# One block for the slot plan and the first projection, and the side tables cleared from ScalarE's queue

**Profiler page.** The page is one execution under the profiler, slowest core; times in us unless marked ns, Lnnn a source line. Parts: engine busy times, 40 slices in busy tenths (PEclk is TensorE's granted clock), DMA queues, the critical chain, the costliest instruction groups (busy, mean ns, idle before and its releaser), DMA issues. The chain is left out here.

```text
span 14248.6 us, 262806 instructions
## 1 busy us (share of the span) xinstructions
PE 9778.3 (69%) x50542; PEld 8212.0 (58%) x50543; DVE 9408.0 (66%) x33123; ACT 4372.9 (31%) x11434; POOL 9271.1 (65%) x8716
## 2 busy tenths in 40 slices
PE   3566665698777775444444454569999999990897
PEld 1555555545666665344444444457777777770786
DVE  4667677766555555555555555568777778788898
ACT  2111111242000000211111111246666666661673
POOL 2777777203777775688888888537777777771113
PEclk9888888897555555666666666789999999995998
DMA  5444444254333333555555555545555555551995
GB/s 185 124 127 129 128 128 128 83 202 158 106 107 107 104 107 101 83 70 70 70 70 70 69 70 70 115 134 145 146 145 145 145 145 146 145 146 54 248 239 141
DMA packets 2084145, 1747.51 MB, mean 123 GB/s; under 512 B 655256, under 2 KB 1809529, under 8 KB 2069371
## 3 DMA queue, kind: packets, MB, share of 16 engines
q0 software_dynamic: 485696, 722.14, 25.3%
q1 hardware_dynamic: 1534906, 965.68, 24.2%
q10 hardware_dynamic: 63360, 57.70, 1.4%
HBM read 1280.80 MB, written 525.27 MB: 127 GB/s over the span
## 5 line engine op out<-in xcount | busy, mean ns | idle before, releaser
L1465 POOL DMA_INDIRECT scratch_side<-e_sums,e_index x1760 | 2771.9, 1575 | 549.1 <-issue 524.9
L1182 POOL DMA_INDIRECT e_msg<-scratch_hw,e_gidx x1760 | 1676.1, 952 | 1322.5 <-ACT e_gidx L1220 786.5
L580 POOL DMA_INDIRECT e_kv<-scratch_kv,e_gidx x1760 | 1734.3, 985 | 690.2 <-issue 510.3
L1960 POOL DMA_INDIRECT e_skv<-scratch_skv,e_gidx x1760 | 1751.8, 995 | 647.7 <-issue 546.9
L1480 PE MATMUL e_ps_j<-e_same,e_collect 128*128 128x128 f32 x3520 | 896.4, 435 | 1795.2 <-DVE e_same L1531 1795.2
L1480 PEld LDWEIGHTS e_ps_j<-e_same,e_collect 128*128 128x128 f32 x3520 | 767.3, 321 | 1915.1 <-DVE e_same L1531 1673.1
L1997 PE MATMUL e_ps_h<-l_kvq,e_spread 128*128 x3520 | 1508.1, 510 | 106.7 <-issue 60.5
L1210 PE MATMUL e_ps_a<-e_msg,e_collect 128*128 128x128 f32 x3520 | 904.0, 438 | 650.3 <-issue 358.4
L614 PE MATMUL e_ps_a<-e_vals,e_collect 128*128 128x152 f32 x3520 | 666.5, 340 | 890.6 <-DVE e_vals L701 887.4
L1210 PEld LDWEIGHTS e_ps_a<-e_msg,e_collect 128*128 128x128 f32 x3520 | 785.3, 328 | 685.1 <-issue 393.6
L614 PEld LDWEIGHTS e_ps_a<-e_vals,e_collect 128*128 128x128 f32 x3520 | 552.9, 217 | 1003.4 <-issue 523.9
(11 more groups left out here) (334 smaller groups left out, 23275.0 us busy)
## 6 DMA issues: line engine op xcount, KB each, us to landing
e_srow<-scratch_srcrow SPq DMA_DIRECT2D x440, 256.0 KB, 3.4
scratch_v<-e_vo SPq DMA_DIRECT2D x440, 256.0 KB
s_vin<-scratch_v SPq DMA_DIRECT2D x440, 256.0 KB, 4.2
scratch_hw<-m_hw SPq DMA_DIRECT2D x98, 1024.0 KB, 4.2
e_attr<-scratch_attr SPq DMA_DIRECT2D x1760, 34.0 KB
scratch_attr<-in_attr SPq DMA_DIRECT2D x68, 832.0 KB
e_dlr<-scratch_dlrow SPq DMA_DIRECT2D x440, 128.0 KB, 3.2
e_dlr<-scratch_dlrow ACTq DMA_DIRECT2D x440, 128.0 KB, 3.1
```

The source lines that it names most:

```text
L580: pool.indirect_dma_start(out=kv[:, b % KB, u, :], out_offset=None, in_=dram.kv, in_offset=bass.IndirectOffsetOnAxis(ap=gidx[:, b // KB, b ...
L1182: pool.indirect_dma_start(out=msg[:, b % KB, u, :], out_offset=None, in_=dram.hw, in_offset=bass.IndirectOffsetOnAxis(ap=gidx[:, b // KB, ...
L1465: pool.indirect_dma_start(out=dram.side[u], out_offset=bass.IndirectOffsetOnAxis(ap=index[:, b % KB, u:u + 1], axis=0), in_=sums[:, b % KB ...
L1960: pool.indirect_dma_start(out=skv[:, b % B3, u, :], out_offset=None, in_=dram.skv, in_offset=bass.IndirectOffsetOnAxis(ap=gidx[:, b // B3, ...
```

**Timings so far.**

| | us |
|---|---|
| median of 3 executions | 14250.11 (14238.89 to 14253.34) |
| the profiled execution | 14250.64 |
| its span in the profile | 14248.6 |
| first instruction of the plan | 30.58 |
| first instruction of the projection | 180.93 |
| first instruction of the edge loop | 354.72 |

**Reference program.**

```python
h = jnp.maximum(_layernorm(x, axis=-1), 0.0)
Q = (h @ Wq.T).reshape(N, N_HEADS, D_HEAD)
K = (h @ Wk.T).reshape(N, N_HEADS, D_HEAD)
V = (h @ Wv.T).reshape(N, N_HEADS, D_HEAD)
score = jnp.einsum('ehd,ehd->eh', K[src], Q[dst]) / np.sqrt(D_HEAD).astype(np.float32)
s = jnp.exp(jnp.clip(score, -5.0, 5.0))[:, :, None]
wV = jax.ops.segment_sum(V[src] * s, dst, num_segments=N)
...
side_embed = jax.ops.segment_sum(w[:, None] * x[col], row, num_segments=n)
```

**Change tried.**

`plan_slots` and `clear_tables` are gone as functions, and their work is in one block with the projection, `plan_and_project`. The plan's first part (until the slot table is stored) comes ahead of the steps. From step 2 on, every third step ends with the placing of a chunk; its conversion comes four steps later, its stores one step after that, its transposes six steps and its copies on ScalarE seven steps after the placing. The clears are issued by ScalarE, one at the end of each of the steps 6 to 41. The plan's large tiles lie in `nodes`, which is free until the edge loop; its mask is no longer double-buffered, and the placing ends with one more wait.

```diff
-def plan_slots(nc, keep, dram, src, dst, etype, eweight):
...
-def project_qkv(nc, keep, dram, x, wqkv, q, zero):
+def plan_and_project(nc, keep, dram, x, wqkv, q, nodes, zero):
 
     ctx = ExitStack()
-    st = Stage(nc, ctx, "qkv")
+    st, pl = Stage(nc, ctx, "qkv"), Stage(nc, ctx, "plan")
     HT = NW // 2
+    B = range(2)
+    src, dst, etype, eweight = dram.src, dram.dst, dram.et, dram.ew
     with ctx:
...
+        room = [nodes[:, k * NT:(k + 1) * NT] for k in range(6)]
+        drow, jump, mask, prod = room[0].bitcast(I32), room[1], room[2], room[3]
+        row = nodes[:, 4 * NT:6 * NT].rearrange("p (j t) -> p j t", j=2)
...
+        ps_s = pl.ps("ps_s", [P, 2, 4, P])
...
+        def chunk_at(s, lag):
+            c, rest = divmod(s - lag, 3)
+            return c if rest == 0 and 0 <= c < NC else None
+
         with nc.Block() as block:
             @block.sync
             def _(sp):
...
                     after(sp, h_ready, j, 4)
                     sp.dma_start(xt[:, j % 4], pair(x, j)).then_inc(x_in[j % 4], 16)
 
+                def store_chunk(c):
+                    b = c % 2
+                    sp.wait_ge(rows_ready, c + 1)
+                    sp.dma_start(dram.dlrow[c * P:(c + 1) * P, :], dlb[:, b, :]).then_inc(rows_out[b], 16)
+                    sp.dma_start(dram.srcrow[c * P:(c + 1) * P, :], flt[:, b, 1, :]).then_inc(rows_out[b], 16)
+                    sp.dma_start(dram.dlflat[c * P:(c + 1) * P, :], flt[:, b, 0, :]).then_inc(rows_out[b], 16)
+                    sp.dma_start(dram.dstflat[c * P * P + 1:(c + 1) * P * P + 1].rearrange("(s e) -> s e", e=P),
+                                 flt[:, b, 4, :]).then_inc(rows_out[b], 16)
+
+                sp.dma_start(drow, dst.rearrange("(p f) -> p f", p=P)).then_inc(loaded, 16)
                 load(0)
                 sp.dma_start(w[:], wqkv).then_inc(w_in, 16)
                 load(1)
                 load(2)
+                sp.wait_ge(bv_ready, 1)
+                for j in B:
+                    sp.dma_start(dram.plan[j].rearrange("(p c) -> p c", p=P), bv[:, j, :]).then_inc(stored, 16)
+                sp.dma_start(dram.dstflat[0:1].unsqueeze(0), none[0:1, :]).then_inc(none_out, 16)
+                sp.wait_ge(stored, 32)
+                for j in B:
+                    sp.dma_start(row[:, j, :], dram.plan[j].partition_broadcast(P)).then_inc(rows_back, 16)
                 for s in range(HT + 3):
                     if s + 3 < HT:
                         load(s + 3)
+                    c = chunk_at(s, 7)
+                    if c is not None:
+                        store_chunk(c)
+                        if c == NC - 1:
+                            sp.wait_ge(tk_ready, NC)
+                            for j in B:
+                                sp.dma_start(dram.tk[j].rearrange("(c p) -> p c", p=P), tki[:, j, :],
+                                             allow_slow_non_contiguous=True).then_inc(tk_stored, 16)
                     j = s - 2
                     if 0 <= j < HT:
                         after(sp, hT_ready, j)
...
                     if 0 <= j < HT:
                         after(sp, kv_ready, j)
                         sp.dma_start(pair(dram.kv, j), kv[:, j % 3]).then_inc(kv_out[j % 3], 16)
+                sp.wait_ge(tk_stored, 32)
+                sp.dma_start(keep.window[0:1, :], dram.tk[1:2, :]).then_inc(tk_back, 16)
                 for k in range(3):
                     sp.wait_ge(hT_out[k], 16 * len(range(k, HT, 3)))
                     sp.wait_ge(kv_out[k], 16 * len(range(k, HT, 3)))
+                for b in B:
+                    sp.wait_ge(rows_out[b], 64 * NC // 2)
+                sp.wait_ge(none_out, 16)
 
             @block.gpsimd
             def _(pool):
-                clear_tables(pool, nc, dram, zero)
+                nc.gpsimd.iota(sid[:], [[P, NC]], base=0, channel_multiplier=1,
+                               allow_small_or_imprecise_dtypes=True).then_inc(iota_done, 1)
+                nc.gpsimd.memset(zero[:], 0.0).then_inc(dram.zero_made, 1)
+                for c in range(NC):
+                    pool.wait_ge(tk_ready, c + 1)
+                    if c > 1:
+
+                        pool.wait_ge(rows_ready, c - 1)
+                    for j, table in enumerate((dst, src, etype, eweight)):
+                        pool.indirect_dma_start(
+                            out=raw[:, c % 2, j, :].bitcast(table.dtype), out_offset=None,
+                            in_=table.rearrange("(t e) -> t e", e=P),
+                            in_offset=bass.IndirectOffsetOnAxis(ap=tki[:, 0, c:c + 1], axis=0)).then_inc(got[c % 2], 16)
 
             @block.vector
             def _(dve):
+                n = [0]
+
+                def link(ins):
+
+                    n[0] += 1
+                    ins.then_inc(v, 1)
+                    dve.wait_ge(v, n[0])
+
+                def place(c):
+                    link(nc.vector.tensor_scalar(mask, row[:, 0, :], sid[:, c:c + 1], None, ALU.is_le))
+                    nc.vector.tensor_reduce(tk[:, 0, c:c + 1], mask, AX, ALU.add)
+                    link(nc.vector.tensor_tensor_reduce(out=prod, in0=mask, in1=jump, scale=1.0, scalar=sid[:, c:c + 1],
+                                                        op0=ALU.mult, op1=ALU.add, accum_out=tk[:, 1, c:c + 1]))
+                    nc.vector.tensor_scalar(tki[:, 0, c:c + 1], tk[:, 0, c:c + 1], -1.0, None, ALU.add)
+
+                    link(nc.vector.tensor_scalar(tk[:, 1, c:c + 1], tk[:, 1, c:c + 1], float(NW), None, ALU.min))
+                    nc.vector.tensor_scalar(base[:, c:c + 1], tk[:, 1, c:c + 1], float(-P), None, ALU.mult)
+                    link(nc.vector.tensor_copy(tki[:, 1, c:c + 1], tk[:, 1, c:c + 1]))
+                    dve.sem_inc(tk_ready, 1)
+
+                def convert(c):
+                    b = c % 2
+                    dve.wait_ge(got[b], 64 * (c // 2 + 1))
+                    if c > 1:
+
+                        dve.wait_ge(rows_out[b], 64 * (c // 2))
+                        dve.wait_ge(cols_turned, c - 1)
+                    link(nc.vector.tensor_copy(flt[:, b, 4, :], raw[:, b, 0, :]))
+                    nc.vector.tensor_copy(flt[:, b, 1:3, :], raw[:, b, 1:3, :])
+                    nc.vector.tensor_copy(flt[:, b, 3, :], raw[:, b, 3, :].bitcast(F32))
+                    link(nc.vector.tensor_scalar(flt[:, b, 0, :], flt[:, b, 4, :], base[:, c:c + 1], None, ALU.add))
+                    nc.vector.tensor_copy(dlb[:, b, :], flt[:, b, 0, :]).then_inc(rows_ready, 1)
+
                 nc.vector.memset(q[:, NW * D:], 0.0)
+                link(nc.vector.memset(none[:], -1.0))
+                link(nc.vector.memset(nil[:], 0.0))
+                dve.wait_ge(loaded, 16)
+                dv = drow.rearrange("p (c e) -> p c e", e=P)
+                link(nc.vector.tensor_scalar(abi[:, 0, :], dv[:, :, 0], 7, None, ALU.arith_shift_right))
+                link(nc.vector.tensor_scalar(abi[:, 1, :], dv[:, :, P - 1], 7, None, ALU.arith_shift_right))
+                link(nc.vector.tensor_copy(ab[:], abi[:]))
+                link(nc.vector.scalar_tensor_tensor(out=cnt[:], in0=ab[:, 1, :], scalar=1.0, in1=ab[:, 0, :],
+                                                    op0=ALU.add, op1=ALU.subtract))
+                nc.vector.tensor_tensor_scan(incl[:], cnt[:], nil[:], 0.0, ALU.add, ALU.add).then_inc(cnt_ready, 1)
+                dve.wait_ge(pe_done, 1)
+                link(nc.vector.tensor_copy(offs[:], ps_s[:, 1, 3, 0:1]))
+
+                link(nc.vector.scalar_tensor_tensor(out=bv[:, 0, :], in0=incl[:], scalar=offs[:, 0:1], in1=cnt[:],
+                                                    op0=ALU.add, op1=ALU.subtract))
+                nc.vector.tensor_tensor(bv[:, 1, :], ab[:, 0, :], bv[:, 0, :], ALU.subtract).then_inc(bv_ready, 1)
+
                 for s in range(HT + 1):
                     j = s - 1
                     if j >= 0:
...
                         for u in range(2):
                             t = nc.vector.bn_aggr(mv[:, s % 2, u, :], stats[:, s % 2, u, :])
                         t.then_inc(var_ready, 1)
+                    if s == 2:
+                        dve.wait_ge(rows_back, 32)
+                        link(nc.vector.tensor_copy(jump[:, 0:1], row[:, 1, 0:1]))
+                        link(nc.vector.tensor_tensor(jump[:, 1:NT], row[:, 1, 1:NT], row[:, 1, 0:NT - 1], ALU.subtract))
+                        dve.wait_ge(iota_done, 1)
+                    c = chunk_at(s, 2)
+                    if c is not None:
+                        place(c)
+                    c = chunk_at(s, 6)
+                    if c is not None:
+                        convert(c)
+                dve.wait_ge(kept, NC)
+                link(nc.vector.scalar_tensor_tensor(out=keep.srct[:], in0=keep.srcf[:], scalar=float(RT), in1=keep.et[:],
+                                                    op0=ALU.mult, op1=ALU.add))
+                dve.wait_ge(tk_back, 16)
```

(105 more changed lines are left out.)

**After the run.** Faster: a run takes 0.60% less time than it did.

| | us |
|---|---|
| median before, 4 executions | 14248.16 (14238.89 to 14253.34) |
| median after, 4 executions | 14163.38 (14157.77 to 14168.89) |
| ratio | 0.9940, 95% interval 0.9927 to 0.9953 |
| the profiled execution after, its span | 14165.87, 14164.1 |
| first instruction of the edge loop, before and after | 354.72 and 273.07 |

The kernel is 84.8 us faster. 81.7 us of it are gained ahead of the edge loop; behind its start the two spans differ by 3 us (13893.9 and 13891.0). So nearly the whole result lies in the first 273 us.

A forecast was written before the change was run, and what follows sets the result against it. VectorE's work and a DMA bound were taken to hold the merged stretch: 46.4 + 7.2 + 13 x 12.5 + 11 gives 227, plus a 26 us tail 253 against 354.7; less 6 for queueing, 14250 - 95 = 14155 us, range 14130 to 14195.

The forecast's parts named there:

- The change acts only ahead of the edge loop, and the time behind it stays.: First 355 us only: edge loop starts at 253 instead of 354.7 us, nothing behind its start changes.
- The plan's rows come back at 46.4 us: Start of the merged block: planning waits for its rows until 46.4 us, the first two projection steps done by then.
- Three steps cost 6.75 + 6.6 - 2.0 = 11.3 us: Merged steps from step 2: three plain steps 6.75, one place and convert 6.6, minus two vanished square-root waits 2.0 us.
- The DMA work, 168 full-share us in about 181, holds a group at 12.5 us.: Merged stretch, 46 to 227 us: planning's 24 and the projection's 144 full-share us set a second bound, 12.5 us per group.
- The tail of 26 us stays as it is, and three projection steps fit under it.: From the store of the slot numbers to the next block: 26 us stay exposed, only three projection steps fit under it.
- A clear costs ScalarE an issue of about 0.5 us, mostly hidden.: Clears in the merged block: each costs ScalarE an issue of about 0.5 us, hidden for the most part.
- The strongest way to the other side: Clears back up on ScalarE's queue, holding 36 steps at about 9 us each: some 14330 us; slower had chance 0.02.
- the head: Stretch before the thirteen groups: 46.4 us until the plan's rows return, plus 7.2 for the jump and first place.
- the steps behind the groups: Projection steps 42 to 45, after the thirteen groups: 11 us.
- a queueing on ScalarE: Clears issued by ScalarE in the merged block: 6 us taken off the gain for queueing.

**Why the prediction held in its total, and where its steps missed.**

The main cause: in the kernel before, the 36 clears (26 MB) were written beside the projection, which itself keeps the DMA engines at a share of 0.72 (300 to 340 us), and cost 51.0 us there: with them moved behind the edge loop, it was 122.8 instead of 173.8 us from the projection's first instruction to the edge loop's. Between 209.6 and 258.8 us five of its steps took 9.5 to 10.4 us each instead of 2.25. In the merged kernel the clears are issued from 69.9 to 218.8 us, beside a plan that is bound by VectorE and had kept the DMA engines at a share of only 0.26 by itself, and they cost 1.4 us or nothing (a start of 271.7 against 273.1). This is 50 to 55 of the 81.7 us gained ahead of the edge loop. The overlap of plan and projection alone gives the other 27 to 32: without clears the edge loop starts at 298.7 us in separate blocks and at 271.7 in the merged one, and 5.1 us more were lost in the plan of the kernel before, where the two kernels compared are the same. The move of the clears to ScalarE's queue without the merge gives a start 16.0 us earlier, of which 13.1 lie in the projection, and 0.14% in total.

Point by point:

- *The change acts only ahead of the edge loop, and the time behind it stays.* Right: the loop starts 81.7 us earlier, the total is 84.8 us less, forecast 95.
- *The plan's rows come back at 46.4 us, with the first projection steps done by then, and step 2 with the first place ends at 53.6.* Right: the wait ended at 46.87, the next step opened at 54.57.
- *Three steps cost 6.75 + 6.6 - 2.0 = 11.3 us of VectorE's and the chain's time, since two of the three waits for the square root vanish.* This is the step that failed. Behind the place 0.21 us of the wait was left and behind the convert none, but the third grew from 1.02 to 2.60 us. While VectorE places a chunk TensorE has nothing to do: in the group read in detail it was idle for 4.1 us, the granted clock of the next 4.0 us was 0.50, the lower of its two levels (1.2 GHz), and the four passes of the next product took 2.93 instead of 1.56 us, on the way to the square root. Measured, a group took 13.0 us. With seven extra matmuls in the gap the product took 1.56 us again, the wait 1.03, and the best groups 11.2 us (12.3 on average): the sum of 11.3 is what holds at the full clock. The Trainium skill, "TensorE: Matmul & The Clock Gate", section "HAM oscillation — how this bites in real kernels", says that gaps between bursts send TensorE back to half clock, so that each burst starts cold; by that rule, the trace agrees, once in each group of three steps: in all thirteen the third step opened behind a wait of 2.4 to 2.6 us.
- *The DMA work, 168 full-share us in about 181, holds a group at 12.5 us.* That this came near the 13.0 measured is luck: it was reached by a bound that didn't hold the groups. With the clears taken out of the block the DMA share of the thirteen groups went from 0.89 to 0.53 and a group still took 13.0 us. The bound exists as the second one: with TensorE kept busy, a group took 12.3 us with the clears and 11.7 without.
- *The tail of 26 us stays as it is, and three projection steps fit under it.* Mis-sized: 36.0 us, and 34.0 to 35.2 in the other merged kernels. The steps don't fit under the store of the slot numbers: while its 3,584 single elements are written the DMA share is 0.93 at 54 GB/s, a store of hT lands after 16.2 us (median) and ScalarE stands for 18.27 us. Issued from ScalarE's queue instead of SyncE's, the same store left 34 us from issue to next block and the total gain at 84.9 us. The Trainium skill, "DMA: Bandwidth & Descriptors", section "Issuing engines are not separate DMA queues", says that DMAs of all issuing engines run on the same 16 DMA engines and interleave; this run agrees: on a queue of its own the store took 41.8% of the 16 engines' time for 0.01 MB in 3,616 packets, and a store of hT on the other queue still landed after 14.2 us. That the reason is the count of elements, and not another property of the store, is argued from the packets and the bytes; no kernel stored the same bytes in longer pieces.
- *A clear costs ScalarE an issue of about 0.5 us, mostly hidden.* Right and a little large: 0.33 to 0.42 us, and all 36 together moved the edge loop's start by 1.4 us or nothing.
- *The strongest way to the other side: clears that back up on ScalarE's queue.* It didn't come: a clear landed 4.5 us after its issue (median), and ScalarE's waits in the common steps were for TensorE.

Each of the thirteen groups was 0.5 us dearer than forecast (6.5 us), the head 1.0 and the steps behind the groups 2.5 (13.5 instead of 11), which made 10 us up to the store of the slot numbers (237.05 against 227), and the tail was 10 us dearer: 273 against 253. The gain still missed by only 10 us, 84.8 against 95, and that is in part luck: 6 us had been taken off for a queueing on ScalarE that no run shows, and the part behind the loop's start was 3 us shorter instead of the same.

**What to carry to other kernels.**

Merging two stages is worth most where one leaves a resource idle that the other fills: count what background traffic costs by moving it out of both versions, before the gain is put down to the overlap. When a long piece of work for one engine is put into a pipelined loop, look at what the others do meanwhile; here a TensorE that had stood idle for 4.1 us came back at half clock, and its next product lay on the loop's chain. A store of single elements like this one is no filler to hide other stores under, from either of the two queues tried; it is better put where nothing else needs the DMA engines, which no run here tried.

**What the runs showed of the hardware.**

- TensorE's granted clock fell and rose within one group of three steps: 0.50 for the 4.0 us behind 4.1 us without work, 0.89 for the 3.3 us after that, in the group shown. Over the thirteen groups it was 0.76, with the extra matmuls 0.92.
- The form of the traffic counts beside its amount: the same 36 clears beside the projection cost 51.0 us in a burst and 37.9 us at one a step.
- The slot numbers, 7 KB a store as the profile counts them, landed after 17.8 us from SyncE's queue and 18.4 us from ScalarE's (medians of two). Beside them 128 KB stores of hT landed after 16.2 and 14.2 us; in the common steps, with the clears moved out, it was 2.4 us.
